# LayerNorm's inverse root on GpSimd, the rank-16 matmul in a slot of its own, and a later scaling of attention pairs

**Trace summary.** One profiled execution on the slowest core, in us unless ns is written; L12 is line 12 of the kernel. 1 busy time (PEld: TensorE's weight loads), 2 busy tenths in 40 slices (PEclk: granted clock), 3 DMA queues, 4 the chain that ended last, 5 costly groups with the idle time before them and its releaser, 6 DMA issues.

```text
span 2259.8 us, 60979 instructions; the slowest of 8 cores (2234.5 to 2259.8 us)
## 1 busy us (share of the span) xinstructions
PE 1948.6 (86%) x22544; PEld 707.5 (31%) x22544; DVE 600.6 (27%) x1084; ACT 2046.4 (91%) x2289; POOL 219.3 (10%) x190
## 2 busy tenths in 40 slices
PE   4678878899989899888989999898989999899976
PEld 1222333333333333333333333332333333333323
DVE  2441321223222322223222322122222322122214
ACT  2359999999999899999999999998999999999973
POOL 2100000011011100010010100010010100010011
PEclk9889999999999999999999999999999999999998
DMA  9836221012121212112121202122121312123111
GB/s 140 141 84 150 69 71 31 31 52 90 39 79 46 96 48 68 45 56 74 47 85 47 98 30 82 41 64 73 44 87 39 103 41 79 40 92 113 48 58 38
DMA packets 89417, 155.95 MB, mean 69 GB/s; under 512 B 19888, under 2 KB 60080, under 8 KB 89136
## 3 DMA queue, kind: packets, MB, share of 16 engines
q1 hardware_dynamic: 65680, 107.12, 14.8%
q0 software_dynamic: 23456, 44.93, 8.8%
HBM read 109.88 MB, written 40.89 MB: 67 GB/s over the span
## 4 chain that ended last, share of the span: by engine, by line
ACT 61%; issue 16%; PE 8%; DMA 6%; DVE 4%; SPq 4%; ACTq 1%; DVEq 0%; POOL 0%; POOLq 0%
ACT Psb L939 60%; SPq L461 3%; DMA rbc<-rec 2%; DMA bf_sb<-sinT 2%; PE PS L796 1%; ACTq L936 1%; DVE rec L1051 1%; PE PS L813 1%; DMA osb<-hT 1%; PE PS L696 1%; PE PS L850 1%; DMA x_scr<-X 1%; ACT lnv L927 1%; PE PS L687 1%; PE PS L823 1%
## 5 line engine op out<-in xcount | busy, mean ns | idle before, releaser
L939 ACT ACTIVATE Psb<-PS 128x1024 bf16<-128x1024 f32 x2048 | 1944.8, 1024 | 59.1 <-PE PS L796 45.0
L796 PE MATMUL PS<-Qsb,Ksb 64*128 64x512 bf16 x4096 | 804.9, 388 | 202.4 <-ACT Psb L939 190.5
L813 PE MATMUL PS<-Psb,Vsb 128*32 128x512 bf16 x8192 | 635.0, 387 | 0.6 <-ACT Psb L939 0.5
L796 PEld LDWEIGHTS PS<-Qsb,Ksb 64*128 64x128 bf16 x4096 | 213.0, 93 | 759.2 <-issue 753.9
L823 PE MATMUL PS<-Psb,ones_sb 128*32 128x256 bf16 x8192 | 403.9, 274 | 0.0
L823 PEld LDWEIGHTS PS<-Psb,ones_sb 128*32 128x32 bf16 x8192 | 220.2, 98 | 222.3 <-issue 6.0
L1074 DVE TENSOR_TENSOR X<-PS,X 128x512 f32<-128x512 f32 x112 | 77.3, 691 | 628.7 <-PE PS L742 316.5
L813 PEld LDWEIGHTS PS<-Psb,Vsb 128*32 128x32 bf16 x8192 | 128.2, 94 | 237.5 <-issue 237.3
L742 PE MATMUL PS<-wbuf,osb 128*128 128x512 bf16 x448 | 135.6, 384 | 10.5 <-DVE osb L1086 10.5
L771 PE MATMUL PS<-wbuf,osb 128*128 128x512 bf16 x448 | 136.9, 388 | 0.0
L1056 DVE TENSOR_TENSOR osb<-PS,rbc 128x512 bf16<-128x512 f32 x64 | 44.3, 692 | 332.8 <-DMA rbc<-rec 332.8
(11 more groups left out here) (104 smaller groups left out, 673.8 us busy)
## 6 DMA issues: line engine op xcount, KB each, us to landing
wbuf<-wo_p POOLq DMA_DIRECT2D x32, 512.0 KB, 5.9
rbc<-rec SPq DMA_DIRECT2D x512, 32.0 KB, 1.9
X<-h SPq DMA_DIRECT2D x28, 512.0 KB, 3.6
x_scr<-X SPq DMA_DIRECT2D x28, 512.0 KB, 2.7
X<-x_scr SPq DMA_DIRECT2D x28, 512.0 KB, 3.3
wbuf<-wf_p POOLq DMA_DIRECT2D x28, 512.0 KB, 6.3
out<-X SPq DMA_DIRECT2D x28, 512.0 KB, 2.8
X<-W_ffn SPq DMA_DIRECT2D x16, 512.0 KB, 4.5
```

Source lines behind the costliest of these rows:

```text
L796: m = pe.matmul(PS[:, b0 + 512 * hh:b0 + 512 * (hh + 1)], Ksb[rows, k0:k0 + 128], Qsb[rows, 512 * p:512 * (p + 1)], tile_position=(64 * hh ...
L813: pe.matmul(PS[32 * j:32 * (j + 1), b0:b0 + 512], Vsb[:, v0:v0 + 32], Psb[:, p0 + 512 * (j // 2):p0 + 512 * (j // 2 + 1)], start=first and ...
L939: act.activation(Psb[:, 1024 * (g % 4):1024 * (g % 4 + 1)], PS[:, 1024 * (g % 2):1024 * (g % 2 + 1)], AF.Exp, scale=0.125).then_inc(sem["e ...
```

**Old kernel.**

| what | before |
|---|---|
| median of 3 runs | 2263.8 us (2263.78 to 2267.35) |
| profiled execution, its own time | 2261.3 us |
| span of its slowest core (core 5); all cores | 2259.8 us; 2234.5 to 2259.8 |
| ScalarE (ACT) busy | 2046.4 us, 91% |
| TensorE (PE) busy | 1948.6 us, 86% |
| VectorE (DVE) busy | 600.6 us, 27% |
| GpSimd (POOL) busy | 219.3 us, 10% |
| mean granted TensorE clock of the slowest core | 0.976 |

**Reference program.**

```python
def _layernorm(x, axis=-1, eps=1e-5):
    m = jnp.mean(x, axis=axis, keepdims=True)
    v = jnp.var(x, axis=axis, keepdims=True)
    return (x - m) / jnp.sqrt(v + eps)
...
        scores = jnp.einsum('bqhd,bkhd->bhqk', q, k) / jnp.sqrt(jnp.float32(DH))
        attn = jax.nn.softmax(scores, axis=-1)
        out = jnp.einsum('bhqk,bkhd->bqhd', attn, v)
        return out.reshape(bsz, seq, H * DH) @ W_o + b_o
...
        y = jnp.einsum('bsd,df->bsf', x, w) + bias
        lora = jnp.einsum('bsr,rf->bsf', jnp.einsum('bsd,dr->bsr', x, a), b)
        return y + lora
...
    x = _layernorm(x + _L0_attn_ref(x, ...))
    x = _layernorm(x + _L0_ffn_ref(x, ...))
```

**Modification.** In the main loop the inverse root leaves ScalarE. GpSimd adds eps to the variance and raises it to the power of -1/2, in the same place in the list of slots. The closing rank-16 matmul of each half of "f" gets a slot of its own instead of following two matmuls in the fourth slot, so a phase of "f" has 44 slots with "z" instead of 36. The scaling of a finished pair comes 12 units after its end instead of 10. The rest of the diff renames semaphores and counts.

```diff
@@ seq: the second phase's slots (five per half instead of four)
-                for i in range(8):
-                    seq.append((122, ("f", qt, sub, i // 4, i % 4)))
+                for half in range(2):
+                    for i in range(5):
+                        seq.append((122, ("f", qt, sub, half, i)))
...
-            for ph, kind in ((1, "o"), (2, "f")):
+            for ph, kind, i in ((1, "o", 3), (2, "f", 4)):
                 for sub in range(4):
-                    e = when[kind, qt, sub, 1, 3]
+                    e = when[kind, qt, sub, 1, i]
                     at(T, e + 2, ("la", qt, ph, sub))
                     at(T, e + 4, ("ap", qt, ph, sub))
...
@@ order of a pair's closing steps
-        for k, off in enumerate((1, 2, 3, 4, 5, 5, 5 + max(1, NKC // 6))):
+        for k, off in enumerate((1, 2, 3, 4, 5, 5, 5 + max(1, NKC // 4 - 1))):
             ep_at.setdefault(min((P + 1) * NKC + off, NG), []).append((P, k))
...
@@ GpSimd
+            gp.memset(half_sb[:, :], -0.5).then_inc(sem["init"], 1)
             gp.memset(eps_sb[:, :], 1e-5).then_inc(sem["init"], 1)
...
+                if st[0] == "la":
+                    n = ln_no(*st[1:])
+                    if n == 0:
+                        gp.wait_ge(sem["init"], 4)
+                    gp.wait_ge(sem["ln_dve"], 4 * n + 3)
+                    gp.tensor_tensor(vare[:, :], mv[:, 1:2], eps_sb[:, 0:1], op=ALU.add
+                                     ).then_inc(sem["ln_rstd"], 1)
+                    gp.wait_ge(sem["ln_rstd"], 2 * n + 1)
+                    gp.tensor_tensor(rstd[:, :], vare[:, :], half_sb[:, :], op=ALU.pow
+                                     ).then_inc(sem["ln_rstd"], 1)
                 if st[0] == "ap" and st[2] == 1:
...
@@ TensorE, step "f"
-                    if sub == 0 and half == 0:
+                    if sub == 0 and half == 0 and c2 < 4:
                         pe.wait_ge(ld_wf[c2], 16 * (qt + 1))
-                    for c in (2 * c2, 2 * c2 + 1):
+                    for c in range(2 * c2, min(8, 2 * c2 + 2)):
                         pe.matmul(bank(7), osb_tok(qt, sub, c),
                                   wbuf[:, 1024 * c + 512 * half:1024 * c + 512 * (half + 1)],
                                   start=(c == 0), stop=False)
-                    if c2 == 3:
+                    if c2 == 4:
                         pe.matmul(bank(7), zb_sb[:, :], bpad_sb[:, 512 * half:512 * (half + 1)],
                                   start=False, stop=True).then_inc(sem["mm_misc"], 1)
...
@@ ScalarE
-            def tail_step(st):
-                if st[0] == "la":
-                    n = ln_no(*st[1:])
-                    act.wait_ge(sem["ln_dve"], 4 * n + 3)
-                    act.activation(lnv[:, :], mv[:, 1:2], AF.Ln, bias=eps_sb[:, 0:1]
-                                   ).then_inc(sem["ln_act"], 1)
-                    act.wait_ge(sem["ln_act"], 2 * n + 1)
-                    act.activation(rstd[:, :], lnv[:, :], AF.Exp, scale=-0.5
-                                   ).then_inc(sem["ln_act"], 1)
...
-                for st in bg_at.get(g, ()):
-                    tail_step(st)
...
@@ VectorE
                 if st[0] == "ap":
                     n = ln_no(*st[1:])
-                    dve.wait_ge(sem["ln_act"], 2 * n + 2)
+                    dve.wait_ge(sem["ln_rstd"], 2 * n + 2)
                     dve.tensor_scalar(Xt(n), Xt(n), mv[:, 0:1], rstd[:, 0:1], op0=ALU.subtract,
                                       op1=ALU.mult).then_inc(sem["ln_dve"], 1)
```

More of the change, by code:

```diff
@@ L112 @@
     "mm_oe", "tr_e", "mm_ze", "mm_fe",
-    "ev_ckv", "ev_cq", "ev_kr", "ev_kn", "exp_done", "ln_act", "x1b_e", "x1t_e", "fin_e", "lnr_e",
+    "ev_ckv", "ev_cq", "ev_kr", "ev_kn", "exp_done", "ln_rstd", "x1b_e", "x1t_e", "fin_e", "lnr_e",
     "rope_k", "ev_v", "rope_q", "ev_misc", "den_free", "rec_done", "nrm_done", "ln_dve",
@@ L208, in build_program @@
     mv = sbt("mv", [128, 2], F32)
-    lnv = sbt("lnv", [128, 1], F32)
+    vare = sbt("vare", [128, 1], F32)
+    half_sb = sbt("half_sb", [128, 1], F32)
     rstd = sbt("rstd", [128, 1], F32)
@@ L343, in build_program @@
         for st in bg_at[g]:
-            if st[0] in ("qr", "qp", "tr", "z") or (st[0] in ("o", "f") and st[4] == 3):
+            if st[0] in ("qr", "qp", "tr", "z") or (st[0], st[-1]) in (("o", 3), ("f", 4)):
                 misc_no[st] = n_misc
@@ L348, in misc_of @@
     def misc_of(st):
-        return misc_no[st[:4] + (3,)] if st[0] in ("o", "f") else misc_no[st]
+        last = {"o": 3, "f": 4}
+        return misc_no[st[:4] + (last[st[0]],)] if st[0] in last else misc_no[st]
     def ln_no(qt, ph, sub):
@@ L630, in tail_step @@
                     else:
-                        gp.wait_ge(sem["mm_misc"], misc_no["f", qt, 3, 1, 3] + 1)
+                        gp.wait_ge(sem["mm_misc"], misc_no["f", qt, 3, 1, 4] + 1)
                     gp.dma_start(out=wbuf[:, 2048 * c:2048 * (c + 1)],
@@ L816, in values @@
                 if g == 0:
-                    pe.wait_ge(sem["init"], 3)
+                    pe.wait_ge(sem["init"], 4)
                 if first and P:
@@ L937, in _ @@
                 if g == 0:
-                    act.wait_ge(sem["init"], 3)
+                    act.wait_ge(sem["init"], 4)
                 act.activation(Psb[:, 1024 * (g % 4):1024 * (g % 4 + 1)],
@@ L1054, in ep_step @@
                     if qt >= 2 and p == 0:
-                        dve.wait_ge(sem["mm_misc"], misc_no["f", qt - 2, 3, 1, 3] + 1)
+                        dve.wait_ge(sem["mm_misc"], misc_no["f", qt - 2, 3, 1, 4] + 1)
                     dve.tensor_tensor(osb_pair(qt, p), bank(4 + P % 2), rbc[:, :], op=ALU.mult
@@ L1067, in tail_step @@
             def tail_step(st):
-                if st[0] in ("o", "f") and st[4] == 3:
+                if (st[0], st[-1]) in (("o", 3), ("f", 4)):
                     qt, sub, half = st[1:4]
@@ L1092, in tail_step @@
                     if qt == 0 and sub == 0:
-                        dve.wait_ge(sem["init"], 3)
+                        dve.wait_ge(sem["init"], 4)
                     dve.tensor_copy(zb_sb[0:16, :], PS[0:16, 3584:3712]).then_inc(sem["ev_misc"], 1)
@@ L1175, in z_copy @@
                 if i == 0:
-                    dve.wait_ge(sem["init"], 4)
+                    dve.wait_ge(sem["init"], 5)
                 dve.tensor_copy(zbe[i][0:16, :], PS[0:16, 1024 * i + 512:1024 * i + 640]
```

**Estimate beforehand.** ScalarE's exponentials were taken to bound the kernel: 2048 of them fill 1944.8 us. The sum was 2264 - 31 (Ln and Exp) - 8 (slot) - 1 (scaling) = 2224 us, range 2209 to 2242.

**Effect.** The kernel now needs 3.6% less time.

The kernel with the change took 2185.65 us (median of 4 runs, 2178.43 to 2186.7) against 2263.98 us before, a ratio of 0.9644 with a 95% interval of 0.9621 to 0.9667: 78 us less, some twice what was forecast. Some later runs had a die at a lower clock, and the times and ratios given here leave them out.

What follows compares the result with a forecast made beforehand.

Steps and rivals of the forecast that it cites:

- Ln and Exp off ScalarE: ScalarE's stream: 56 pairs at 0.52 us, 29 us, plus 7.0 us of waits for the variance; 31 of 36 us counted.
- the shorter worst slot: Second phase of 7 tails: exponentials every 0.965 instead of 0.929 us, 25 us over 100 units each; a third counted, 8 us.
- the later scaling of a pair: VectorE's scaling two units (1.9 us) later, said to free VectorE for evictions, worth 1 or 2 us; 1 us counted.
- own way to a slower kernel: Slow GpSimd power holds VectorE before the scaling, bank 7 stays full, TensorE and ScalarE stall 56 times: 2281 us; slower 0.04.
- the 7.0 us of these waits: ScalarE waits 7.0 us for the variance at the head of its queue; counted with the 29 us on the bounding stream.

**Why the prediction fell short: a wait put at 1 us that was worth about 30.**

The prediction gave 2224 us (2209 to 2242) as a sum of three terms: 31 us for Ln and Exp off ScalarE, 8 us for the shorter worst slot, 1 us for the later scaling of a pair. The kernel took 2185.65 us, 38 us below that and outside the range. The direction and the bounding engine were right. Of the 38 us some 28 are the scaling's term and some 14 the slot's; the root's was a few us too large.

**The main cause** of the missing time is a wait whose removal the forecast put at 1 us. VectorE stood in front of a pair's scaling until its broadcast had landed, and through VectorE's order this held up TensorE and ScalarE. With the scaling two units later and nothing else changed the old kernel took 32 us less; with the scaling put back from 12 to 10 units the changed kernel took 29 us more (within some 9 us). Put back on ScalarE in the changed kernel, Ln and Exp cost 27 us. The other 22 of the 78 us are the own slot together with what the parts share; it was not undone by itself. In the traces, over tiles 1 to 7 and averaged over the cores, the two undone parts cost 18 us (scaling) and 26 us (root) of 74, so on an average core the scaling is the smaller of the two.

Added to the old kernel one at a time, the parts gave 39 us (root), 32 us (scaling) and about 20 us (slot, two runs), 91 us in all, 13 more than together. A middle tile (tiles 1 to 6 of 0 to 7, read from the starts of the exponentials and averaged over the cores) shows where they overlap: 6.8, 5.6 and 3.5 us one at a time are 15.9 us, together they gave 11.1. Units 168 to 175, 2.3 us too long, were mended by the root for 2.0 us, by the slot for 2.3 and by the scaling for 1.5, so 3.5 us are counted twice there.

**The step that failed** was "that frees VectorE for evictions, worth 1 or 2 us", said of the later scaling. The prediction had VectorE's 332.8 us of waiting for the broadcast in 64 waits before it and put 1 us into the sum, worked out from no row. It didn't ask what stood behind the waiting scaling in VectorE's order. Its own way to a slower kernel named this very mechanism, VectorE in front of the scaling while bank 7 stays full, but only for a slow power on GpSimd and not for the kernel as it was. At two of the eight pairs' ends in a tile a copy that empties PSUM bank 7 stood behind the scaling and TensorE waited for it. At a third stood an addition with the statistics that ScalarE's Ln waited for.

In one case of the first kind VectorE waited until 1221.54 us, the copy followed at 1222.14, TensorE had waited 2.01 us for it and ScalarE 1.90 us for TensorE. With the scaling two units later and nothing else changed, ScalarE's idle time for TensorE before the exponentials fell from 45.0 to 20.5 us and the kernel by 32 us. Some 10 us of either number belong to the first tile; in tiles 1 to 7, averaged over the cores, it fell from 28.8 to 3.5 us. With the scaling in its old place but as a copy that needs no broadcast (which leaves out the division by the softmax sums), the numbers were 10.7 us on the slowest core and 0.4 us on average, and the kernel was 56 us faster, about 9 us of it behind the loop. So it is the wait, not the place. The old profile had it in view: TensorE waited 20.1 us in 8 waits for the copy of the queries' rotary part and 10.5 us in 7 for the copy of the transposes, both VectorE's. The Trainium skill states ("TensorE: Matmul & The Clock Gate", section "Architectural detail: the array is 16× 32×32, not 1× 128×128") that VectorE's and ScalarE's queues are strictly first in, first out; this trace agrees, with the copy at 1222.14 us behind the scaling at 1221.54.

**The clock took its part.** Some of TensorE's stalls are followed by stretches at the lower clock. In this one TensorE waited 2.21 us for the copy of the queries' rotary part, behind the scaling; VectorE's timeline, then TensorE's:

```profile
1285.42 0.69 DVE L1056 TENSOR_TENSOR osb<-PS,rbc 128x512 bf16<-128x512 f32 x1 [1.91 <-DMA rbc<-rec]
1286.02 0.74 DVE L1001 TENSOR_SCALAR qra<-PS,bqr_sb 128x512 bf16<-128x512 f32 x1
```

```profile
1286.91 0.59 PE L670 MATMUL PS<-cq_sb,wqr_sb 128*128 128x512 bf16 x1 [2.21 <-DVE qra L1001]
```

Windows of the kernel before around this stall, and around the stall of 2.01 us that ended at 1222.97, with the granted clock third from the end:

```profile
1262.00:1282.00 20.00, 19.12 (x232) 6.88 (x235) 4.65 (x9) 19.94 (x22) 2.13 (x2) 1.00 0.16 47
1282.00:1287.00 5.00, 2.76 (x40) 1.00 (x32) 2.58 (x5) 4.31 (x7) 2.15 (x4) 0.93 0.78 237
1287.00:1293.00 6.00, 6.00 (x44) 1.47 (x43) 3.97 (x7) 3.46 (x4) 1.04 (x1) 0.50 0.73 287
...
1222.00:1226.00 4.00, 2.79 (x36) 1.03 (x40) 0.82 (x2) 2.04 (x3) 0.00 (x0) 1.00 0.02 4
1226.00:1230.00 4.00, 4.00 (x52) 1.37 (x48) 0.00 (x0) 4.00 (x6) 0.00 (x0) 1.00 0.00 0
```

From 1282 to 1287 TensorE was busy for 2.76 of 5 us, and from 1287 to 1293 its granted clock was 0.50, the lower of its two levels (1.2 against 2.4 GHz): ScalarE, busy 19.94 of 20 us before, was busy 3.46 of 6 us. After the other stall the granted clock stayed at 1.00. Summed over tiles 1 to 7, the records of the granted clock have 30.7 us at the lower level per core before, 2.1 us with the later scaling alone, none without the wait, 2.6 us after; with the root alone it was 14.5 us and with the own slot alone 17.5 us. Of ScalarE's 2.54 idle us in the window at 0.50, 1.20 lie ahead of its next exponential, at 1288.20, and belong mostly to the stall itself; the other 1.34 us fall in the 4.8 us behind. An estimate from that one place: 0.28 us lost for each us at the lower level, some 8 us of the gain. No run isolated the clock. The same page of the Trainium skill (section "What's actually happening") gives 1.2 GHz as the idle level of TensorE; the granted clock of 0.50 behind this stall agrees.

**The inverse root** was priced well, at 31 us: 56 x 0.52 us = 29 us in the stream, and 27 us when it was put back into the changed kernel. Taken out of the old kernel it gave 39 us, because there ScalarE also waited for the variance, at one place of a tile where VectorE took the statistics late, held up by the scaling (in one tile, scaling at 1351.07 us after a wait of 7.29 us, Ln at 1353.63 after a wait of 1.16). The prediction had the 7.0 us of these waits, but not their tie to the scaling: the later scaling alone took them away too. Stream and waits are 36 us, and the 3 us above that lie within the interval (35 to 43 us). GpSimd's power took 551 ns and VectorE waited 41.3 us for it in all instead of 36.5 us for ScalarE; the feared slow power did not come about. For the price of such small instructions the Trainium skill ("ScalarE: Activation LUTs", section "What ACT_TABLE_LOAD costs") gives about 280 ns plus 0.83 ns an element for an instruction with a per-partition bias; the trace has 287 ns for Ln.

**The own slot** was put at 8 us, for a shorter worst slot in the second phase, and gave about 20 us alone. The term itself came out: outside three places a middle tile was 1.1 us shorter with the own slot alone, 8 us over 7 tiles. Its size was luck in part: it was a third, taken without a row for the third, of the 25 us that exponentials every 0.965 instead of 0.929 us would cost. The stretch after, at 0.945 us, would give 17 us over 123 units and 7 tiles, more than the tiles show. What the prediction left out is that other slots move too: away from two pairs' scalings (units 168 to 175: 9.85 to 7.52 us, 40 to 47: 9.40 to 8.17) and onto another's (136 to 143: 7.70 to 8.89 us), a stall that the later scaling takes away.

**Given back**: units 112 to 119 went from 7.60 to 8.35 us. At unit 112 TensorE wants to reuse bank 7 for the next query projection while VectorE is still at the rotation, which now follows a later scaling. With the later scaling alone these units took 8.13 us, without the wait 7.56 us. TensorE's timeline in the kernel after:

```profile
1250.06 0.38 PE L689 MATMUL PS<-cq_sb,wq_sb 128*128 128x512 bf16 x1 [1.32 <-DVE Qsb L1016]
```

It waits 1.32 us for the copy of the projection before. The group lost 0.75 us a tile, 5 us over 7 tiles. What else could be won there was not tried.

**What to carry to other kernels.**

An engine at 27% load that waits in order can still be on the critical path: look at the instruction directly behind each long wait, and ask who waits for that one. Here one wait on a DMA in VectorE's order held TensorE and ScalarE too and cost about 30 us. The units of such a schedule are first an order: two units later meant that the copy, or the statistics, stood ahead of the wait. When slots of a static schedule are shifted, list again which of them fall on such a wait, since a stall can move rather than vanish.

**What the runs showed of the hardware.**

GpSimd's power of -1/2 on 128x1 took 551 ns and its addition 193 ns, 744 ns together beside the 0.52 us that Ln and Exp took of ScalarE's stream. After a stall of TensorE of 2.21 us the granted clock was at 0.50 for the next 6 us while TensorE was busy all the time, and ScalarE lost another 1.34 us behind the stall; after one of 2.01 us it stayed at 1.00.
